# Group sums and direct waits in the ring of gathered rows of two graph convolutions

### What is the reference?

```python
def gcn_conv(x, src, dst, W, b, n):
    h = x @ W
    loop = jnp.arange(n, dtype=src.dtype)
    s = jnp.concatenate([src, loop])
    d = jnp.concatenate([dst, loop])
    deg = jax.ops.segment_sum(jnp.ones(s.shape, h.dtype), d, num_segments=n)
    dinv = jnp.where(deg > 0, jax.lax.rsqrt(jnp.maximum(deg, 1.0)), 0.0)
    norm = dinv[s] * dinv[d]
    msg = h[s] * norm[:, None]
    out = jax.ops.segment_sum(msg, d, num_segments=n)
    return out + b
...
x = gcn_conv(x, src, dst, W1, b1, n)          # 256 -> 128 columns
x = jax.nn.relu(batch_norm(x, g1, be1))
x = gcn_conv(x, src, dst, W2, b2, n)          # 128 -> 64 columns
x = jax.nn.relu(batch_norm(x, g2, be2))
cat = jnp.concatenate(feats, axis=1)
return jax.nn.relu(cat @ Wfc + bfc)
```

### Which lines change?

Four units share one PSUM bank, side by side, and TensorE counts a group of four when it is summed. It waits for rows, one-hot matrices and a free bank once a group, and for blocks rather than pairs; VectorE counts one-hots by groups, and waits for sums by groups. GpSimd waits on the count of sums itself for a block to be free, with numbers that it loads for eight blocks at a time (divided by four when they are worked out). SyncE only waits for blocks to land and announces them, in order.

```diff
--- before.py
+++ after.py
@@ -1624,11 +1624,15 @@
                      AP(unit_end.tensor, PB - 1, [[0, 1], [PB, BLOCKS - NB], [1, 1]])).then_inc(s_ends, 16)
-def make_frees(nc, dve, link, free_f, free_row, s_ends, s_free):
+def make_frees(nc, dve, link, free_f, free_row, s_ends, s_free, shift=0):
     link(nc.vector.memset(free_f[:, 0:NB], -1.0))
     dve.wait_ge(s_ends, 16)
+    if shift:
+        link(nc.vector.tensor_copy(free_row[:, :], free_f[:, :]))
+        link(nc.vector.tensor_scalar(free_row[:, :], free_row[:, :], shift, None, ALU.arith_shift_right))
+        link(nc.vector.tensor_copy(free_f[:, :], free_row[:, :]))
     link(nc.vector.tensor_scalar(free_f[:, :], free_f[:, :], float(USED + 1), None, ALU.add))
     nc.vector.tensor_copy(free_row[:, :], free_f[:, :]).then_inc(s_free, 1)
@@ -1649,8 +1653,9 @@
     unit_end, unit_table = lists[0:2]
     src_cols, dlu_cols = lists[-2:]
     R = 4
-    AHEAD = 4
-    LEAD = 4
+    JOINT = 4
+    SHARED = UL // JOINT
+    FREES = 8
     SLOTS = NB * PB
     COUNTS = (1 << 15) - 1
     with ExitStack() as ctx:
@@ -1658,16 +1663,18 @@
         dcol = [sb(ctx, f"{name}_dcol{u}", [P, CH]) for u in range(2)]
         dlu_col = sb(ctx, f"{name}_dlu", [P, 2 * UNITS])
         table_row = sb(ctx, f"{name}_table", [1, 3, UNITS], I32)
+        need_row = sb(ctx, f"{name}_needs", [1, UNITS // JOINT], I32)
         utile_row = table_row[0:1, 0, :]
         free_f = sb(ctx, f"{name}_free_f", [1, BLOCKS])
         free_row = sb(ctx, f"{name}_free", [1, BLOCKS], I32)
         G = sb(ctx, f"{name}_g", [P, SLOTS * 2, width])
         S = work[:, 0:2 * CH * P].rearrange("p (c d) -> p c d", d=P)
         sums = ps(ctx, f"{name}_sums", [P, R, 512])
-        rows_in = [sem(f"{name}_rows_in{v}") for v in range(SLOTS)]
-        rows_ready, ring_free, dcol_ready = sem(f"{name}_rows_ready"), sem(f"{name}_ring_free"), sem(f"{name}_dcol_ready")
+        rows_in = [sem(f"{name}_rows_in{v}") for v in range(NB)]
+        rows_ready, dcol_ready = sem(f"{name}_rows_ready"), sem(f"{name}_dcol_ready")
         onehot_done = sem(f"{name}_onehot_done")
         sum_done, add_done = sem(f"{name}_sum_done"), sem(f"{name}_add_done")
+        s_needs = sem(f"{name}_needs_ready")
         s_idx, s_lists, s_dlu, s_ends, s_free, s_dve = (sem(f"{name}_{x}") for x in ("idx_in", "lists", "dlu_in", "ends_in", "free_ready", "dve"))
         half = UITERS // 2
@@ -1682,47 +1689,33 @@
             def _(sp):
                 def announce(b, r):
-                    for k in range(PB * b, PB * b + PB):
-                        sp.wait_ge(rows_in[k], 32 * (r + 1))
-                        sp.sem_inc(rows_ready, 1)
-
-                def release(used):
-
-                    sp.wait_ge(sum_done, used & COUNTS)
-                    sp.sem_inc(ring_free, 1)
+                    sp.wait_ge(rows_in[b], 16 * PC * (r + 1))
+                    sp.sem_inc(rows_ready, 1)
                 sp.dma_start(idx[:, :], src_cols).then_inc(s_idx, 16)
                 load_ends(nc, sp, free_f, unit_end, s_ends)
                 sp.dma_start(table_row[0:1, 0:2, :], AP(unit_table.tensor, 0, [[0, 1], [UNITS, 2], [1, UNITS]])).then_inc(s_lists, 16)
-                sp.dma_start(table_row[0:1, 2, :], AP(unit_table.tensor, 3 * UNITS, [[0, 1], [1, UNITS]])).then_inc(s_lists, 16)
+                sp.dma_start(table_row[0:1, 2, :], AP(unit_table.tensor, 2 * UNITS, [[0, 1], [1, UNITS]])).then_inc(s_lists, 16)
                 sp.dma_start(dlu_col[:, :], dlu_cols).then_inc(s_dlu, 16)
                 sp.sem_inc(rows_ready, READY)
-                sp.wait_ge(s_free, 1)
-                for b in range(NB - LEAD):
-                    announce(b, 0)
-                with sp.Fori(1, BLOCKS // NB) as i:
-                    regs = load_frees(nc, free_row[0:1, bass.ds(NB * i, NB)], mybir.EngineType.SP)
-                    for v in range(NB):
-                        release(regs[v])
-                        announce((v - LEAD) % NB, i if v >= LEAD else i - 1)
-                done = BLOCKS // NB * NB
-                regs = load_frees(nc, free_row[0:1, done:BLOCKS], mybir.EngineType.SP)
-                for b in range(done, BLOCKS):
-                    release(regs[b - done])
-                    announce((b - LEAD) % NB, (b - LEAD) // NB)
-                for b in range(BLOCKS - LEAD, BLOCKS):
+                for b in range(BLOCKS):
                     announce(b % NB, b // NB)
-                sp.sem_inc(rows_ready, UL * UITERS - TILES + 1 - PAIRS)
+                sp.sem_inc(rows_ready, 1 + (UL * UITERS - TILES) // PB - (PAIRS - 1) // PB)
             @block.gpsimd
             def _(pool):
                 pool.wait_ge(s_idx, 16)
                 for b in range(BLOCKS):
+                    if b == NB:
+                        pool.wait_ge(s_free, 1)
                     if b >= NB:
-                        pool.wait_ge(ring_free, b - NB + 1)
+                        if (b - NB) % FREES == 0:
+                            frees = load_frees(nc, free_row[0:1, b:min(b + FREES, BLOCKS)])
+                        pool.wait_ge(sum_done, frees[(b - NB) % FREES])
+                        take_waits(pool, held)
                     for c in range(b * PC, b * PC + PC):
                         pool.indirect_dma_start(G[:, c % (2 * SLOTS), :], None, table,
-                                                bass.IndirectOffsetOnAxis(idx[:, c:c + 1], 0)).then_inc(rows_in[c // 2 % SLOTS], 16)
+                                                bass.IndirectOffsetOnAxis(idx[:, c:c + 1], 0)).then_inc(rows_in[b % NB], 16)
             if fc:
                 @block.scalar
@@ -1750,8 +1743,8 @@
                 def onehots(u, b):
                     for c in range(2 * b, 2 * b + 4):
                         last = nc.vector.tensor_scalar(S[:, u * CH + c, :], iota_row[:, :], dcol[u][:, c:c + 1], None, ALU.is_equal)
-                        if c % 2:
-                            last.then_inc(onehot_done, 1)
+                    if b % JOINT == JOINT - 2:
+                        last.then_inc(onehot_done, 1)
                 def iteration(m, u, i, fc, more):
                     _, tiles = nc.values_load_multi_w_load_instructions(
@@ -1761,10 +1754,12 @@
                         columns(m + 1, 1 - u)
                     for b in range(UL):
                         n = m * UL + b
-                        dve.wait_ge(sum_done, n + 1 + 2 * UL)
-                        dve.wait_ge(add_done, n + R)
+                        if b % JOINT == 0:
+                            dve.wait_ge(sum_done, n // JOINT + 1 + USED)
+                        if n:
+                            dve.wait_ge(add_done, n)
                         t = flat[:, bass.ds(tiles[b] * width, width)]
-                        nc.vector.tensor_tensor(t, t, sums[:, b % R, 0:width], ALU.add).then_inc(add_done, 1)
+                        nc.vector.tensor_tensor(t, t, sums[:, n // JOINT % R, b % JOINT * width:(b % JOINT + 1) * width], ALU.add).then_inc(add_done, 1)
                         if more and b % 2:
                             onehots(1 - u, b - 1)
                         if fc and b == 2:
@@ -1772,9 +1767,10 @@
                     if fc:
                         fc.finish(dve, m, u, i)
-                make_frees(nc, dve, Link(dve, s_dve), free_f, free_row, s_ends, s_free)
-                dve.sem_inc(add_done, R)
+                make_frees(nc, dve, Link(dve, s_dve), free_f, free_row, s_ends, s_free, shift=2)
                 dve.wait_ge(s_lists, 32)
+                last_of = table_row[0:1, 2, :].rearrange("o (g j) -> o g j", j=JOINT)[:, :, JOINT - 1:JOINT].rearrange("o g j -> o (g j)")
+                nc.vector.tensor_copy(need_row[:, :], last_of).then_inc(s_needs, 1)
                 dve.wait_ge(s_dlu, 16)
                 if fc:
                     dve.wait_ge(fc.s_w, 32)
@@ -1789,20 +1785,24 @@
                 def iteration(m, u, i, fc, more):
                     why = "pair numbers are clamped, and taken modulo the slots, where they are worked out"
-                    _, regs = nc.values_load_multi_w_load_instructions(
-                        table_row[0:1, 1:3, bass.ds(m * UL, UL)], engines=[mybir.EngineType.PE], min_val=0, max_val=READY + 1 + UNITS,
+                    _, slots = nc.values_load_multi_w_load_instructions(
+                        table_row[0:1, 1, bass.ds(m * UL, UL)], engines=[mybir.EngineType.PE], min_val=0, max_val=NB * PB - 1,
                         skip_runtime_bounds_check_because=why)
-                    slots = [nc.s_assert_within(r, 0, NB * PB - 1, skip_runtime_bounds_check_because=why) for r in regs[0:UL]]
-                    needs = regs[UL:2 * UL]
+                    _, needs = nc.values_load_multi_w_load_instructions(
+                        need_row[0:1, bass.ds(m * SHARED, SHARED)], engines=[mybir.EngineType.PE], min_val=0, max_val=READY + 1 + UNITS // PB,
+                        skip_runtime_bounds_check_because=why)
```

(14 more changed lines are left out.)

### What did one profiled run look like?

One profiled execution on the slowest core, in us unless ns is written; L12 is line 12 of the kernel. 1 busy time (PEld: TensorE's weight loads), 2 busy tenths in 40 slices (PEclk: granted clock), 3 DMA queues, 4 the chain that ended last, 5 costly groups with the idle time before them and its releaser, 6 DMA issues. The chain is left out here.

```text
span 8414.3 us, 113509 instructions
## 1 busy us (share of the span) xinstructions
PE 4784.4 (57%) x27409; PEld 3579.8 (43%) x27409; DVE 3592.5 (43%) x10995; ACT 2129.4 (25%) x6088; POOL 4741.7 (56%) x4797
## 2 busy tenths in 40 slices
PE   3687777777877877753333333333544555444545
PEld 2455455555555554543233233323434444444434
DVE  6566555666666565662222222222322222222224
ACT  4455555555555555540000000000100000000001
POOL 3644444444444444356666666666366666666665
PEclk9888888888888888875666565556555555555555
DMA  6655445555555554451111111111211111111114
GB/s 201 202 148 151 144 141 148 146 148 153 147 150 148 153 145 144 116 177 45 46 46 46 46 47 47 46 46 47 51 29 30 30 30 30 30 29 30 30 25 135
DMA packets 518284, 778.47 MB, mean 93 GB/s; under 512 B 144324, under 2 KB 394972, under 8 KB 517481
## 3 DMA queue, kind: packets, MB, share of 16 engines
q0 software_dynamic: 176288, 376.45, 17.6%
q1 hardware_dynamic: 303586, 359.85, 13.7%
q10 hardware_dynamic: 37783, 34.96, 1.3%
HBM read 693.70 MB, written 81.14 MB: 92 GB/s over the span
## 5 line engine op out<-in xcount | busy, mean ns | idle before, releaser
L1724 POOL DMA_INDIRECT c_g<-conv_table,c_idx x3128 | 2963.7, 947 | 1651.4 <-issue 922.3
L1803 PE MATMUL c_sums<-c_g,acc 128*128 x7040 | 1606.3, 395 | 2576.2 <-issue 1272.4
L1803 PEld LDWEIGHTS c_sums<-c_g,acc 128*128 128x128 f32 x7040 | 1482.8, 298 | 2798.8 <-issue 2744.7
L1036 POOL DMA_INDIRECT acc<-gat_table,ga_idx x1564 | 1517.6, 970 | 1716.3 <-DVE ga_wg L1288 1184.2
L1767 DVE TENSOR_TENSOR acc<-acc,c_sums 128x128 f32 (+1 forms) x1760 | 443.5, 252 | 3288.4 <-DMA ga_h<-h_parts 1158.5
L1365 PE MATMUL ga_dstp<-ga_oht,ga_h 128*128 128x256 bf16 x5280 | 902.8, 305 | 337.6 <-issue 327.6
L1415 PE MATMUL ga_sums<-ga_wg,ga_S 128*128 128x265 f32 x3520 | 1038.1, 438 | 98.4 <-issue 58.0
L1221 DVE SCALAR_TENSOR_TENSOR ga_prod<-acc,ga_a_dst,ga_dstp 128x512 f32<-128x512 f32 x880 | 628.2, 739 | 652.9 <-issue 431.5
L1365 PEld LDWEIGHTS ga_dstp<-ga_oht,ga_h 128*128 128x128 bf16 x5280 | 558.5, 107 | 671.6 <-issue 492.2
L1415 PEld LDWEIGHTS ga_sums<-ga_wg,ga_S 128*128 128x128 f32 x3520 | 705.4, 212 | 323.9 <-issue 118.5
L1752 DVE TENSOR_SCALAR acc<-iota_row,c_dcol 128x128 f32<-128x128 f32 x3520 | 810.8, 305 | 1.3 <-issue 0.3
(11 more groups left out here) (247 smaller groups left out, 3639.5 us busy)
## 6 DMA issues: line engine op xcount, KB each, us to landing
ga_h<-h_parts SPq DMA_DIRECT2D x880, 192.0 KB
ga_dl<-dl_rows SPq DMA_DIRECT2D x110, 512.0 KB
c_g<-conv_table,c_idx POOLq DMA_INDIRECT x3128
acc<-gat_table,ga_idx POOLq DMA_INDIRECT x1564
h_parts<-h_split SPq DMA_DIRECT2D x14, 1344.0 KB
gat_table<-h_out SPq DMA_DIRECT2D x14, 952.0 KB
x_rows<-md_x SPq DMA_DIRECT2D x14, 896.0 KB
fc_x<-x_rows ACTq DMA_DIRECT2D x98, 128.0 KB
```

The lines of the kernel that those rows point to most:

```text
L1036: pool.indirect_dma_start(G[:, (v * PC + j) * HROW:(v * PC + j + 1) * HROW], None, gat_table, bass.IndirectOffsetOnAxis(idx[:, c:c + 1], 0 ...
L1724: pool.indirect_dma_start(G[:, c % (2 * SLOTS), :], None, table, bass.IndirectOffsetOnAxis(idx[:, c:c + 1], 0)).then_inc(rows_in[c // 2 % ...
L1803: last = nc.tensor.matmul(sums[:, b % R, 0:width], S[:, u * CH + 2 * b + j, :], flat[:, bass.ds(slots[b] * (2 * width) + j * width, width) ...
```

### How fast was the old version?

| | us |
|---|---|
| time, median of 3 runs | 6798.64 (6786.97 to 6801.5) |
| the profiled execution, its span | 8414.3 |
| first gather of the first convolution, in that span | 3729.4 |
| last gather of the second convolution | 8311.0 |
| PE, DVE, ACT, POOL busy | 4784.4, 3592.5, 2129.4, 4741.7 |

### What was predicted before the run?

The prediction took GpSimd's gathers to bound both convolutions. From 6799 us it took 593 us of stalls and added 115 us of loads, giving 6321 us, taken as 6340 us; range 5950 to 6740 us.

### Faster or slower?

About level: a run takes 0.27% more time than it did.

The changed kernel took 6816.06 us (median of 7 runs, 6799.01 to 6821.9) against 6797.61 us before (7 runs, 6786.97 to 6801.5): ratio 1.0027, 95% interval 1.0017 to 1.0037. It is slower by some 18 us; the forecast was 6340 us.

A forecast was written before the change was run, and what follows sets the result against it.

The forecast's parts named there:

- GpSimd's gathers bound both convolutions: Both convolutions: 3128 indirect DMAs of 947 ns, 2963.7 us in all, are the limit; TensorE's 1606.3 us of sums isn't.
- The change takes away most of 593.5 us of stalls: GpSimd's gathers in both convolutions: most of 593.5 us, 214 waits for SyncE's release, goes when GpSimd awaits sums itself.
- the sum itself: The whole kernel's time: 6799 - 593 + 115 = 6321 us, taken as 6340 us.
- gathers issued faster in the timed runs: Convolutions: timed runs may issue gathers faster than the profiled execution, stalling more on five blocks; larger gain, no size given.
- A landing must take over 20 us: Gathers of the convolutions: a block needs over 20 us to land, at 5.0 us a block.
- the five-block window of SyncE's order: Convolutions: SyncE releases block b only after announcing b-5, so GpSimd has at most five blocks under way; the ring holds ten.
- The numbers that GpSimd loads cost 115 us: GpSimd's path in the convolutions: 97 loads, each making a gap of 1.49 us instead of 0.30 us, cost some 115 us.
- The strongest way to end slower: landings at a fixed rate bring the stalls back: Convolutions: landings at a fixed rate return the stalls as waits for sums; loads remain, about 6900 us; slower 0.10.

### Why was the prediction wrong?

The main cause: **there was no wait to remove.** In a second profiled execution of the unchanged kernel, which at 6806.8 us was as long as its timed runs, GpSimd waits for SyncE's release not once, and issues a gather every 1.25 us from end to end; each convolution takes 1564 such steps, 1955.5 us, whichever engine passes the news of a free block.

- *GpSimd's gathers bound both convolutions.* Right: 946 ns and a step of 0.30 us before, 949 ns and the same step after, and TensorE waits for rows 1574 us before and 2140 us after.
- *The change takes away most of 593.5 us of stalls.* This is the step that failed. The stalls were read in one execution of 8414 us, while the timed ones took 6799 us. The second profiled execution of the same kernel has none. The warning was in the sum itself: 8414 and 6799 us were noted side by side, and then 593 us of the one were subtracted from the other. I explained the difference by gathers issued faster in the timed runs, but their pitch outside the stalls is the same 1.25 us; from the first gather on, the first execution was 591 us longer than the second, which is the waiting itself, and the other 1016 us of its excess came before the convolutions.
- *A landing must take over 20 us, and the five-block window of SyncE's order is what stalls.* Wrong for the timed runs: a landing takes 2.5 us, far less than the five blocks (25 us) that the old order allows. It was wrong for the first execution as well. With the DMA transfers of its trace put to the gathers in order of time, a gather's last transfer ends a median of 2.2 us after the gather's start, and 99 in 100 end within 3.0 us, as in the second execution. What came late there was the news of the sums: VectorE began to add a sum a median of 6.9 us after the recorded end of its last product, against 0.15 us in the second execution. Why it came late in that one execution stays open; the stages that the change leaves alone were long in it as well (first gather of the convolutions at 3729 us, and at 2713 us in the second).
- *The numbers that GpSimd loads cost 115 us.* Wrong too. The price of a load was read from one gap of 1.49 us in the attention stage of the first execution, at 1524.64 us, but no load stands there: in that trace the nearest ones begin at 1495.8 and 1559.6 us, and the gap before the first gather after a load begins has a median of 0.30 us over the stage's 49 loads, which is the plain step. (The two convolutions have 96 loads, not 97.) With GpSimd's own waits and loads alone in the kernel the time was 1.0005 of before (0.9995 to 1.0015), and the stretch of the convolutions 0.9 us longer. The 48 loads of a convolution leave no idle time over 0.3 us.
- *The strongest way to end slower: landings at a fixed rate bring the stalls back.* This wasn't it either; there are no such waits in the changed kernel.

What made it slower was in no term of the sum: the groups of four. With the group sums alone in the kernel, and the old order of release kept, the time was 1.0025 of before (1.0014 to 1.0036), the whole loss. It has two parts. Some 5.6 us are the ends of the convolutions: after the last landing TensorE sums four units in 3.67 us where two were left in 1.97, and the adds start when all four are done. Some 11 us are stretched gathers: summing by fours moves VectorE's one-hots in time against the gathers, so that 182 gathers begin 0.08 to 0.14 us into a one-hot that another follows, where 24 did, and 222 exceed 960 ns where 30 did. With the one-hots of all but the first two iterations left out of the changed kernel, 11 do, the gathers are back at 1956 us a convolution, and the time is 1.0000 of before (0.9991 to 1.0009); the longer ends stay, 6.1 us from the first gather to the end. Groups of two lose 9.7 us in that stretch in place of 17.0. That the groups bring so many gathers to that place is counted in the traces, not derived.

How a one-hot stretches a gather is left open. The Trainium skill, in "SBUF — State Buffer", section "SBUF: two separate sides", says that VectorE in certain modes and GpSimd hold a shared pair of SBUF ports exclusively, and that GpSimd then can't write the descriptors of its DMAs. The trace agrees with the direction: of the changed kernel's 222 gathers over 960 ns all but 5 began under a one-hot. It doesn't show a full block: of 830 gathers that began so, 613 were not over 960 ns, and building each one-hot twice added no time. No run here looks at the port itself, or shows whether the one-hots run in such a mode.

### What carries over to other kernels?

Before a wait is priced, compare the span of the profiled execution with the timed runs; where they differ by a quarter, look for what is the same in the timed runs (here count times pitch, 1564 x 1.25 us) and take no stall from it that the timed runs couldn't hold. When one engine issues without a gap, moving semaphores to or from it changes nothing as long as they fit between its instructions. Grouping work behind such an engine saves it nothing and costs twice: the last group is a longer end, and it moves another engine's work in time, which can then fall on a sensitive place in its instructions.

### What did the runs show of the hardware?

- An indirect DMA of 128 rows costs GpSimd 0.95 us and a step of 0.30 us, with rows of 512 bytes (first convolution) and of 256 bytes (second) alike, and lands 2.4 to 2.5 us after issue (medians of the landings that the profiles tell).
- GpSimd's loads of numbers and its waits, when already satisfied, took none of the engine's time that could be seen: 48 loads and 381 waits in a convolution, no idle time over 0.3 us, and 0.9 us over both convolutions. A load takes 1.8 us in GpSimd's queue, while the gathers go on.
- A gather that begins while VectorE builds a one-hot can take up to 1090 ns instead of 945 (changed kernel). Which of them do depends on how the two stand to each other, not on how many one-hots there are: of the gathers that begin 0.08 to 0.14 us into a one-hot with another behind it, 173 of 182 exceed 960 ns in the changed kernel and 22 of 24 in the kernel before.
